# Layer end, transform and table store of a graph attention kernel as one pipeline over quads of tiles

### What does this kernel compute?

```python
deg = segment_sum(ones, dst)
loop_attr = segment_sum(edge_attr, dst) / maximum(deg, 1)[:, None]
src_f, dst_f = concat(src, arange(n)), concat(dst, arange(n))   # each node has a loop to itself
ea_f = concat(edge_attr, loop_attr)
h = x
for l in range(3):
    t = h @ W[l]
    a = (t @ att_src[l])[src_f] + (t @ att_dst[l])[dst_f] + ea_f @ (W_e[l] @ att_edge[l])
    a = where(a > 0, a, 0.2 * a)
    alpha = softmax of a over the edges of one destination
    out = segment_sum(t[src_f] * alpha[:, None], dst_f) + bias[l]
    h = (out - mean(out)) * rsqrt(var(out) + 1e-5) * gamma[l] + beta[l]
y = layernorm(x + h)                                            # no gamma, no beta
```

### Which lines change?

The layer norm between two layers is no longer applied to the tiles. With u = the weighted sums and the self loop, both still undivided by the softmax's denominator, (u - mean) / std * gamma + beta is multiplied by W as: u times a weight matrix scaled by gamma and freed of its column means (made once, in the preamble), that product times 1/std of the node, plus a row `shift` made of beta times W and the layer's bias. The bias is so added to the table's rows. The denominator goes into the epsilon of the variance instead of dividing the sums. Combining, statistics, root, transposes, product, scaling and table store run over 13 quads of up to 4 tiles, each engine one or two quads behind the one before it, and the table is stored by 13 DMAs. The copies into `xs` are gone (TensorE transposes from `nodes`), ScalarE instead of GpSimd scales the self loop's rows, VectorE instead of GpSimd clears `nodes`. After the last layer the two norms and the output stores run over quads in the same way. The last super block of a layer no longer picks logits for a super block that doesn't exist.

```diff
+QUADS = [(t0, min(4, NT - t0)) for t0 in range(0, NT, 4)]
+NQ = len(QUADS)
...
+                    for l in range(1, L):
+                        v.tensor_scalar(wg[:, l - 1, :], wx[:, l, :], gb[:, l - 1, 0:1], None, ALU.mult).then_inc(w_scaled, 1)
+                    dve.wait_ge(w_means, 1)
+                    v.memset(shift[:, 0, D:WXW], 0.0)
+                    v.tensor_copy(shift[:, 0, 0:D], par[:, 0, 0, :])
+                    for l in range(1, L):
+                        v.tensor_tensor(wx[:, l, :], wg[:, l - 1, :], banks[7][:, (l - 1) * WXW:l * WXW], ALU.subtract)
+                        sums = banks[6][:, 64 + (l - 1) * WXW:64 + l * WXW]
+                        v.tensor_tensor(shift[:, l, 0:D], sums[:, 0:D], par[:, l, 0, :], ALU.add)
+                        link(v.tensor_copy(shift[:, l, D:WXW], sums[:, D:WXW]))
+                    v.memset(shift[:, :, C_ONE:C_ONE + 1], 1.0)
...
+                    pe.wait_ge(w_scaled, L)
+                    pe.wait_ge(consts_made, 9)
+                    for l in range(1, L):
+                        t.matmul(banks[7][:, (l - 1) * WXW:l * WXW], mean_of[:, :], wg[:, l - 1, :], start=True, stop=True)
+                        last = t.matmul(banks[6][:, 64 + (l - 1) * WXW:64 + l * WXW],
+                                        gb[:, l - 1, 1:2].broadcast_to([P, P]), wx[:, l, :], start=True, stop=True)
+                    last.then_inc(w_means, 1)
...
+            def product_of(j, k):
+                return banks[2 + 2 * (j % 3) + k // 2][:, (k % 2) * WXW:(k % 2 + 1) * WXW]
...
+                    def store_table(l):
+                        for j, (t0, n) in enumerate(QUADS):
+                            sp.wait_ge(s["h_kept"], l * NQ + j + 1)
+                            sp.dma_start(table[t0 * P:(t0 + n) * P, :].rearrange("(t p) f -> p t f", p=P),
+                                         hbuf[:, t0:t0 + n, 0:ROW]).then_inc(s["table_stored"], 16)
...
-                    sp.wait_ge(s["h_ready"], 1)
-                    sp.dma_start(table.rearrange("(t p) f -> p t f", p=P), hbuf[:, :, :]).then_inc(s["table_stored"], 16)
+                    store_table(0)
...
-                    def scale_h(l):
...
-                        with pool.Fori(0, NT // 7) as ti:
...
+                        pool.wait_ge(s["table_stored"], 16 * NQ * (l + 1))
...
-                        with pe.Fori(0, NT // 7) as ti:
...
+                        def product(j):
+                            pe.wait_ge(s["x_turned_kept"], l * NQ + j + 1)
+                            if j >= 3:
+                                pe.wait_ge(s["h_kept"], l * NQ + j - 2)
+                            pause()
+                            for k in range(QUADS[j][1]):
+                                last = t.matmul(product_of(j, k), xt[:, j % 2, k * P:(k + 1) * P], wx[:, bass.ds(l, 1), :],
+                                                start=True, stop=True)
+                            last.then_inc(s["h_made"], 1)
+                        if isinstance(l, int):
+                            pe.wait_ge(s["x_loaded"], 16)
+                        for j, (t0, n) in enumerate(QUADS):
+                            if not isinstance(l, int):
+                                pe.wait_ge(s["u_made"], (l - 1) * NT + t0 + n)
+                            if j >= 2:
+                                pe.wait_ge(s["x_turned_kept"], l * NQ + j - 1)
+                            pause()
+                            for k in range(n):
+                                last = t.transpose(banks[j % 2][:, k * P:(k + 1) * P], nodes[:, t0 + k, 0:D], ident[:, :])
+                            last.then_inc(s["x_turned"], 1)
+                            if j:
+                                product(j - 1)
+                        product(NQ - 1)
+                        pe.wait_ge(s["h_kept"], (l + 1) * NQ)
...
-                                if bi:
-                                    pick(B - 1, bi - 1, l * 2 * (NSB + 1) + (2 * pr + h + 1) * 2 + q)
+                                if bi and picks:
+                                    pick(B - 1, bi - 1, l * 2 * NSB + (2 * pr + h + 1) * 2 + q)
...
-                    def norm_group(c, done):
...
+                    def scale_self(j):
+                        t0, n = QUADS[j]
+                        for k in range(t0, t0 + n):
+                            a.activation(hbuf[:, k, 0:D], hbuf[:, k, 0:D], ACT.Copy, scale=sm[:, 9, k:k + 1])\
+                                .then_inc(s["self_scaled"], 1)
+                    def self_weights(l):
+                        act.wait_ge(s["f_made"], l)
+                        a.activation(sm[:, 8:10, :], sm[:, 6:8, :], ACT.Exp).then_inc(s["f_exp"], 1)
+                        act.wait_ge(s["f_exp"], l)
+                        act.sem_inc(s["act_paused"], 1)
+                        for j in range(2):
+                            scale_self(j)
+                    def take_std(j, after):
+                        t0, n = QUADS[j]
+                        act.wait_ge(s["var_made"], after)
+                        a.activation(sm[:, 14, t0:t0 + n], sm[:, 13, t0:t0 + n], ACT.Sqrt).then_inc(s["std_made"], 1)
                     def transform(l):
-                        with act.Fori(0, NT // 7) as ti:
...
+                        inner = not isinstance(l, int)
+                        if inner:
+                            self_weights(l)
+                        for j, (t0, n) in enumerate(QUADS):
+                            if inner and j + 2 < NQ:
+                                scale_self(j + 2)
+                            act.wait_ge(s["x_turned"], l * NQ + j + 1)
+                            if j >= 2:
+                                act.wait_ge(s["h_made"], l * NQ + j - 1)
+                            act.sem_inc(s["act_paused"], 1)
+                            a.activation(xt[:, j % 2, 0:n * P], banks[j % 2][:, 0:n * P], ACT.Copy)\
+                                .then_inc(s["x_turned_kept"], 1)
+                            if inner and j:
+                                take_std(j - 1, (l - 1) * NQ + j)
+                        if inner:
+                            take_std(NQ - 1, l * NQ)
...
+                    self_weights(L)
+                    for j in range(NQ + 4):
+                        if j + 2 < NQ:
+                            scale_self(j + 2)
+                        if 1 <= j <= NQ:
+                            take_std(j - 1, (L - 1) * NQ + j)
+                        if 3 <= j <= NQ + 2:
+                            t0, n = QUADS[j - 3]
+                            act.wait_ge(s["v_var"], j - 2)
+                            a.activation(sm[:, 2, t0:t0 + n], sm[:, 1, t0:t0 + n], ACT.Sqrt).then_inc(s["v_std"], 1)
+                        if 4 <= j:
+                            t0, n = QUADS[j - 4]
+                            act.wait_ge(s["v_scales"], j - 3)
+                            for k in range(t0, t0 + n):
+                                last = a.activation(nodes[:, k, 0:D], nodes[:, k, 0:D], ACT.Identity,
+                                                    scale=sm[:, 3, k:k + 1], bias=sm[:, 4, k:k + 1])
+                            last.then_inc(s["out_made"], 1)
...
+                    def combine(l, j):
+                        t0, n = QUADS[j]
+                        dve.wait_ge(s["self_scaled"], (l - 1) * NT + t0 + n)
+                        for k in range(t0, t0 + n):
+                            v.scalar_tensor_tensor(nodes[:, k, 0:D], nodes[:, k, 0:D], sm[:, 8, k:k + 1], hbuf[:, k, 0:D],
+                                                   ALU.mult, ALU.add).then_inc(s["u_made"], 1)
+                    def statistics(l, j):
+                        t0, n = QUADS[j]
+                        for k in range(n):
+                            dve.wait_ge(s["u_made"], (l - 1) * NT + t0 + k + 1)
+                            last = v.bn_stats(stats[:, 0, k, :], nodes[:, t0 + k, 0:D])
+                        last.then_inc(s["stats_made"], 1)
+                    def mean_and_spread(l, j):
+                        t0, n = QUADS[j]
+                        dve.wait_ge(s["stats_made"], (l - 1) * NQ + j + 1)
                         dve.sem_inc(s["dve_paused"], 1)
-                        for k in range(CT):
...
+                        for k in range(n):
+                            last = v.bn_aggr(mv[:, t0 + k, :], stats[:, 0, k, :])
+                        last.then_inc(s["spread_found"], 1)
+                    def variance(l, j):
+                        t0, n = QUADS[j]
+                        dve.wait_ge(s["spread_found"], (l - 1) * NQ + j + 1)
+                        v.tensor_tensor(sm[:, 13, t0:t0 + n], mv[:, t0:t0 + n, 1], sm[:, 11, t0:t0 + n], ALU.add)\
+                            .then_inc(s["var_made"], 1)
+                    def turn_std(l, j):
+                        t0, n = QUADS[j]
+                        dve.wait_ge(s["std_made"], (l - 1) * NQ + j + 1)
```

(113 more changed lines are left out.)

238 lines of the change are left out of this document (59 added, 179 removed).

### Where does the old version spend its time?

One profiled execution on the slowest core, in us unless ns is written; L12 is line 12 of the kernel. 1 busy time (PEld: TensorE's weight loads), 2 busy tenths in 40 slices (PEclk: granted clock), 3 DMA queues, 4 the chain that ended last, 5 costly groups with the idle time before them and its releaser, 6 DMA issues.

```text
span 6985.1 us, 143941 instructions
## 1 busy us (share of the span) xinstructions
PE 4132.1 (59%) x20852; PEld 3484.9 (50%) x20853; DVE 3693.7 (53%) x13845; ACT 1926.6 (28%) x6043; POOL 4819.2 (69%) x5100
## 2 busy tenths in 40 slices
PE   0578877767786525566556655643655665566552
PEld 0477767767675414444444444432444444444441
DVE  4145555555555544555455555563555555555556
ACT  0234444433442212322232223212222222222222
POOL 2377777777777447777777777735777777777762
PEclk9766677776765555555555555555555555555555
DMA  1444444444443122222322232202222222222221
GB/s 52 116 144 137 138 138 143 136 141 131 135 136 104 56 50 80 81 86 80 86 81 86 80 86 81 85 30 67 85 86 81 81 85 86 81 80 85 86 76 48
DMA packets 296184, 650.20 MB, mean 93 GB/s; under 512 B 122117, under 2 KB 162971, under 8 KB 295883
## 3 DMA queue, kind: packets, MB, share of 16 engines
q0 software_dynamic: 163488, 326.43, 18.9%
q1 hardware_dynamic: 130807, 318.79, 13.3%
q10 hardware_dynamic: 1588, 2.40, 0.1%
HBM read 622.36 MB, written 24.82 MB: 93 GB/s over the span
## 4 chain that ended last, share of the span: by engine, by line
POOL 59%; issue 21%; PE 9%; DVE 3%; DMA 1%; ACT 1%; DVEq 1%; POOLq 0%; ACTq 0%; SPq 0%
POOL ring L642 59%; PE bank L830 3%; PE bank L722 2%; PE bank L731 2%; PE bank L754 1%; PE bank L775 1%; DMA table<-hbuf 1%; DVE nodes L1254 1%; DVE nodes L1252 0%; DVE stats L1032 0%; ACT ring L950 0%; PE bank L758 0%; POOL traw L652 0%; DMA ea<-in_edge_attr 0%; ACT xt L932 0%
## 5 line engine op out<-in xcount | busy, mean ns | idle before, releaser
L642 POOL DMA_INDIRECT ring<-table,ixs x4836 | 4585.4, 948 | 1530.5 <-issue 1529.9
L830 PE MATMUL bank<-ring,hot 128*128 x9672 | 2585.6, 435 | 501.8 <-DVE hot L1204 235.6
L830 PEld LDWEIGHTS bank<-ring,hot 128*128 128x128 f32 x9672 | 2114.0, 308 | 722.4 <-issue 714.0
L1199 DVE TENSOR_TENSOR nodes<-nodes,bank 128x134 f32 x4836 | 1424.5, 295 | 1299.5 <-PE bank L830 908.3
L950 ACT ACTIVATE ring<-ring,wcol x4836 | 1456.9, 390 | 136.3 <-DVE ring L1173 131.1
L1204 DVE TENSOR_SCALAR hot<-iota_row,rdcol 128x128 f32<-128x128 f32 x4836 | 1384.6, 306 | 66.4 <-DVE nodes L1184 35.3
L939 ACT ACTIVATE wrow<-diff 62x128 f32<-62x128 f32 x78 | 24.1, 309 | 3485.4 <-DVE diff L1161 3485.4
L775 PE MATMUL bank<-dsplit,hot_t 128*128 x5022 | 737.0, 184 | 348.4 <-issue 108.5
L775 PEld LDWEIGHTS bank<-dsplit,hot_t 128*128 128x128 bf16 x5022 | 554.6, 116 | 649.9 <-issue 572.1
L788 PE MATMUL bank<-ident,scol 128*62 128x128 f32 x78 | 30.6, 393 | 1085.4 <-DVE scol L1123 1085.4
L1054 DVE TENSOR_SCALAR hot_t<-rdall,iota_col 128x512 bf16 (+1 forms) x1296 | 477.5, 369 | 202.2 <-PE bank L775 158.6
(11 more groups left out here) (168 smaller groups left out, 1722.0 us busy)
## 6 DMA issues: line engine op xcount, KB each, us to landing
rdall<-rdrows SPq DMA_DIRECT2D x164, 992.0 KB
ea<-in_edge_attr SPq DMA_DIRECT2D x197, 512.0 KB
ring<-table,ixs POOLq DMA_INDIRECT x4836
strow<-struct SPq DMA_DIRECT2D x80, 155.0 KB
table<-hbuf SPq DMA_DIRECT2D x3, 3185.0 KB, 19.4
tirow<-tirows SPq DMA_DIRECT2D x54, 93.0 KB
tnat<-tcol SPq DMA_DIRECT2D x195, 12.0 KB
out<-nodes SPq DMA_DIRECT2D x6, 448.0 KB
```

The costliest lines, as they stand in the source:

```text
L642: p.indirect_dma_start(ring[:, h * G + k, 0:ROW], None, table, bass.IndirectOffsetOnAxis(ixs[:, h, k:k + 1], 0))\
L830: t.matmul(visit_sum(u), hot[:, u % 8, :], ring[:, bass.ds(h * G + q * HG + u, 1), :], start=True, stop=True)\
L1199: v.tensor_tensor(own, own, visit_sum(u), ALU.add)\
```

### How long did it take before?

| what | before |
|---|---|
| time of the profiled execution / its span | 6987.22 us / 6985.1 us |
| busy: GpSimd, TensorE, VectorE, ScalarE | 4819.2, 4132.1, 3693.7, 1926.6 us |
| share of the chain that ended last: gathers (POOL ring L642) | 59% |
| share of that chain: "issue" | 21% |
| gathers (L642) | 4836, 948 ns each; busy 4585.4 us, idle before them 1530.5 us |
| matmuls that pick destination logits (L775) | 5022, 184 ns each |
| table store (three, 3185 KB each) | 19.4 us from issue to landing |
| granted TensorE clock, mean | 0.567 |

### What was expected?

Gathers bound the kernel inside a layer and stand still between layers, where the change acts. Savings of 104 (borders) + 18 (start) + 18 (picks) + 11 (end) = 151 us give 6847 us; predicted 6850, 8 in 10 between 6805 and 6900.

### Faster or slower?

Run time went down by 3.6%.

The changed kernel takes 6735.88 us (median of 4 runs, 6733.39 to 6762.19) against 6997.66 us: ratio 0.9635, 95% interval 0.961 to 0.9661. That is 262 us, where 151 had been forecast. The profiled execution took 6733.39 us, its span is 6731.6 us.

A forecast was written before the change was run, and what follows sets the result against it.

The forecast's parts named there:

- the borders: Between layers: 132 us without a gather become about 80 on one pipeline of 13 quads; 52 us saved, twice, 104.
- the end: After the last matmul: 129 us become 118, with about 1.75 us per tile on VectorE; 11 us saved.
- the start: Before the first gather: shorter transform and spread store save 22 us, less 4 us for folding weights, 18 in the sum.
- the picks: Logit picks left out of each layer's last super block, half exposed: about 6 us saved, three times, 18.
- the price of a tile on VectorE: Between layers: full pass about 0.3 us, aggregate half; 1.05 us per tile, 52 us for 49 tiles, about 60 with small steps.
- the filling put on top of it: Between layers: two quads of filling, added with 6 us ahead and a last store of about 3 us; border about 80 us.
- TensorE: Between layers: two products and the transpose need 31.8 + 18.1 = 50 us.
- The folding of the weights: At the kernel's start: folding weights costs 4 us, taken off the 22 us saved there.
- The way to a slower kernel: Short VectorE steps each wait; a quad takes 12 us, not 5; borders and end lengthen 30 us each, about 7050 us; slower 0.03.

### Why was the prediction right in direction and wrong in size?

**The main cause.** The kernel became 262 us faster (6997.66 to 6735.88 us) mainly because the steps between two stretches of gathers, and after the last, take less time in their new form; that statistics and transform now overlap, and that the table is stored in parts meanwhile, is the smaller part. The first border, from the last accumulating matmul to the next gather, went from 133.1 to 52.3 us. With statistics and transform one after the other and with one store again, it took 78.7 us: overlap and split store are 26 us of the 81, the shorter steps 54 us. In the whole kernel the two cost 65 us when put back, and 198 us of the 262 stayed. (Inside each half the engines still handed on quads in that run.) With statistics and transform in turn but the store in parts the border took 65.4 us, and the timelines show its steps beside those of before: statistics 53.6 to 31.4 us, transform with its normalizing pass 51.3 to 20.8 us, the scalars per node 7.4 to 5.6 us, and, by the split, the wait for the store 20.7 to 7.3 us. What made the steps shorter was shown in part: going from quads to single tiles cost 65 us (of which 43 at the borders and the end), and taking GpSimd's two passes out of the old kernel alone gained 38 us. TensorE's clock is not the main cause: with single tiles it was granted 0.50 through the border, its lower level, and the border still took 67.1 us, half of 133.1. These shares were measured at different kernels and need not add up. What the dropped passes and staging copies are worth by themselves was not tried.

**Direction, and the place: right.** It was forecast that the gathers stand still at the borders and that the gain lies there. 162 of 253 us between the two profiles do. The sum of 151 us fell short of these 253 by 58 us at the borders, 34 at the end and 16 at the start, and was 6 us too high at the picks.

**The step that failed: the price of a tile on VectorE, and the filling put on top of it (borders: 104 us forecast, 162 measured).** The forecast took 0.3 us for a full pass of VectorE and half of that for an aggregate, from a row that read 10.2 us busy and 278 ns mean for 49 instructions. That made 1.05 us per tile, 1.22 with the small steps, 60 us per border. The row's other number, 10.2 us / 49 = 0.21 us, was nearer the price. In unbroken runs VectorE's instructions start before the record of the one in front ends: a pass that lasts 0.34 us came every 0.26 us, an aggregate every 0.07 us, a tile cost 0.82 us, small steps included, and 13 quads took 43 us where 60 had been put down. The other 20 us of the forecast's 80 were for the scalars ahead, two quads of filling and the last store. Measured were 5.6 us ahead of the quads and 3.9 us behind them; filling took no time of its own, since VectorE, which sets the pace, had the statistics of the next quads to do (2.4 us for each of the first two quads, 4.43 for the third, 3.27 for the others). Doing one pass twice made a border 12 us longer, 0.25 us per tile. The Trainium skill (VectorE: DVE Perf Modes, "Two Vector instructions with no wait between them") says that an instruction which is not held need not wait until the earlier ones have finished; these starts, 0.26 us apart for records of 0.34 us, agree.

**The end: 11 us forecast, 45 measured.** The same mis-sizing: 1.75 us per tile and 32 us for small steps and filling were forecast, 1.42 us per tile (5.70 us per quad) with the small steps in it and about 14 us around it were found. Two more things are part of the 45 us, and the forecast named neither. GpSimd's passes made VectorE's longer in the old kernel, 2.48 us beside them against 1.09 us without them; with these passes gone, the old kernel's end fell from 129.1 to 117.1 us. And the reload of `x`, with GpSimd's pass over it, moved from 6 us behind the last matmul to 52 us ahead of it. With the picks put back that reload came late again: VectorE waited 3.7 us for GpSimd's pass, then ran beside it, where four VectorE passes took 7.67 us instead of 1.12, and the end grew by 13.7 us. The Trainium skill (SBUF — State Buffer, "Who interferes with whom") says that a VectorE instruction with two inputs in SBUF contends with a GpSimd instruction that reads SBUF, and calls the ports that the two share an exclusive lock. The traces agree that such pairs slow each other: the four VectorE passes lasted 1.9 us each, as long as one of GpSimd's instructions (13.46 us for seven), and in the old kernel GpSimd's own passes went from 1.68 to 2.53 us in places.

**TensorE: forecast at 50 us per border, found at 22.** This did not enter the sum, since VectorE's 60 us were longer. The forecast added the busy times of products and transposes of the old transform, 31.8 + 18.1 us; the two overlap there, and together they were 38.65 us busy. In quads, with the granted clock at 0.87 on average instead of 0.66, the same 147 matmuls were 22.2 us busy, and doing every transpose twice lengthened a border by 1 us only. With single tiles the granted clock stayed at 0.50 and TensorE was 50 us busy.

**The start: 18 us forecast, 33.8 measured.** The transform fell from 50 to 22.5 us (226.5 to 249.0), and with one store in place of 13 the first gather came 10 us later (272.8 us against 262.7). Why the transform fell so far was not tried. It no longer goes through GpSimd's copies tile by tile; and the old one loaded ScalarE's function table in each of its seven rounds, 1.28 us each, while TensorE waited for ScalarE 10.9 us in all, where the new one loads it once. The forecast named the copies and not these loads. The 19.4 us that it read as a wait for edge data are also the time to landing of the one table store, and it is the store for which the gathers wait by the program. The folding of the weights in the preamble, priced at 4 us, did not show: `x` arrives at the same time.

**The picks: 18 us forecast, 12 found** in the layers, 6 and 7 us in two of them and nothing in the third. The price was right: with the picks put back, the stretch from the last gather to the last matmul took 6 us more in the first and in the second layer (65.5 and 62.7 us against 59.5 and 56.8). In the third layer the earlier reload used the gain up: GpSimd's pass of 13.2 us now runs in this stretch, seven VectorE passes beside it took 7.47 us, against 1.46 at the same place of the second layer, and the stretch took 63.4 us. Putting the picks back cost 27 us, half of it through the late reload.

**The way to a slower kernel**, with every short VectorE step waiting for its semaphore or a root, did not happen: a quad took 3.27 us and not 12, and VectorE stood idle 1.0 us for roots in a whole border; by the program each wait is for a quad that was handed on one or two quads earlier.

### What carries over to other kernels?

To price a pass in a dense run, take the distance from one start to the next, or divide the busy time of the group by its count (0.26 and 0.28 us here); the mean duration of one record (0.34 us) is nearer to what it costs alone, with a wait behind it. Look in the old trace for one instruction at two durations: here 2.48 and 1.09 us stood in one loop, and the line of the neighbour engine beside them named the cause. Before giving a gain to overlap, ask how long the steps would take one after the other in their new form: the shorter steps gave 54 us at the first border here, running the two stages and the store at the same time 26 us. And look where a pass goes that is moved off the end: it can meet another one there.

### What did the runs show of the hardware that was not expected?

Eight matmuls of a product took 2.11 us at the beginning of a transform and 1.06 us from the third quad on: while runs of 12 matmuls per quad followed each other, the clock rose from 1.2 to 2.4 GHz; with single tiles and a hand-over for each, the granted clock stayed at 0.50. And one pass of seven GpSimd instructions (13.2 to 13.5 us) cost time wherever VectorE worked beside it or waited for it: 13.7 us at the end of the kernel, when the load that it waits for was issued 1 us after the last matmul, and about 6 us in the last super block of the third layer, when the load was issued 52 us before that matmul.
